# A recurrence layer whose centring moves into fp32 spreading products, its sums over heads into four 32-column tiles, its decays into PSUM by ScalarE

**Profile.** How to read it: one execution, slowest core, us unless ns; L and a number is a source line. 1 busy time by engine, 2 the same in 40 slices (tenths; PEclk the granted TensorE clock), 3 DMA queues, 4 the chain that set the end, 5 groups by cost and what they waited for, 6 DMA issues and landing times.

```text
span 114.8 us, 2657 instructions; the slowest of 8 cores (114.8 to 115.2 us)
## 1 busy us (share of the span) xinstructions
PE 104.4 (91%) x931; PEld 71.0 (62%) x934; DVE 87.4 (76%) x213; ACT 70.0 (61%) x217; POOL 47.6 (41%) x102
## 2 busy tenths in 40 slices
PE   5999987999999999999859997899988999889990
PEld 2456765667656666666537644667776798634980
DVE  0346884968887787997696599889799999588852
ACT  3034797988879897999797927262441226524830
POOL 0001066383536668489578000032989794000000
PEclk9999999999999999999999999999999999999999
DMA  2966798900000000000000000000000000000002
GB/s 61 274 170 167 314 342 282 293 14 6 0 3 6 0 0 3 6 0 0 9 0 0 0 6 0 0 0 0 0 3 6 0 0 0 0 0 0 0 0 91
DMA packets 1980, 5.89 MB, mean 51 GB/s; under 512 B 432, under 2 KB 1584, under 8 KB 1840
## 3 DMA queue, kind: packets, MB, share of 16 engines
q1 hardware_dynamic: 1680, 5.40, 15.1%
q10 hardware_dynamic: 288, 0.33, 1.0%
HBM read 5.47 MB, written 0.26 MB: 50 GB/s over the span
## 4 chain that ended last, share of the span: by engine, by line
PE 73%; DVE 14%; ACT 6%; issue 5%; DVEq 0%; ACTq 0%
PE psum L704 13%; PE psum L748 12%; PE psum L143 10%; PE psum L728 8%; PE psum L1384 3%; PE psum L684 3%; PE psum L674 3%; ACT probs L579 3%; DVE s L1062 3%; PE psum L1274 2%; PE psum L245 2%; DVE xj L983 2%; DVE a L1051 2%; PE psum L1455 2%; PE psum L1462 2%
## 5 line engine op out<-in xcount | busy, mean ns | idle before, releaser
L396 POOL TENSOR_SCALAR probs<-probs,recip 128x256 f32<-128x256 f32 x63 | 29.2, 482 | 21.9 <-DVE recip L468 21.8
L579 ACT ACTIVATE probs<-psum,neg_max 128x256 f32<-128x256 f32 x64 | 29.7, 479 | 0.0
L462 DVE TENSOR_REDUCE neg_max<-psum 128x4 f32<-128x1024 f32 x16 | 19.5, 1218 | 2.4 <-PE psum L704 2.4
L704 PE MATMUL psum<-cd,qq 64*128 64x256 f32 x128 | 17.9, 395 | 0.6 <-ACT probs L579 0.6
L748 PE MATMUL psum<-pT,z 128*64 128x256 f32 x128 | 17.2, 391 | 1.3 <-DVE pT L492 1.3
L748 PEld LDWEIGHTS psum<-pT,z 128*64 128x64 f32 x128 | 8.2, 136 | 9.3 <-issue 4.8
L728 PEld LDWEIGHTS psum<-ident,probs 64*128 64x128 f32 x256 | 9.5, 138 | 6.6 <-issue 6.1
L957 POOL TENSOR_TENSOR rs<-r,s 128x256 f32<-128x256 f32 x15 | 11.5, 776 | 4.7 <-ACT r L1185 2.2
L579 ACT ACTIVATION_READ_ACCUMULATOR probs<-psum,neg_max 128x1 f32 x64 | 13.5, 210 | 0.0
L704 PEld LDWEIGHTS psum<-cd,qq 64*128 64x128 f32 x128 | 12.0, 186 | 1.7 <-issue 0.7
L143 PE MATMUL psum<-idle 128*128 128x512 bf16 x37 | 11.6, 458 | 1.6 <-DVE idle L426 1.2
(11 more groups left out here) (146 smaller groups left out, 165.4 us busy)
## 6 DMA issues: line engine op xcount, KB each, us to landing
params_sb<-params_dram SPq DMA_DIRECT2D x1, 3888.0 KB, 15.0
cd<-ctx_dram SPq DMA_DIRECT2D x2, 256.0 KB, 5.7
params_sb<-params_dram SPq DMA_DIRECT2D x1, 322.5 KB, 6.4
params_sb<-params_dram ACTq DMA_DIRECT2D x1, 260.0 KB, 4.0
X<-x_dram SPq DMA_DIRECT2D x1, 256.0 KB, 3.3
out_dram<-X SPq DMA_DIRECT2D x2, 128.0 KB, 1.7
params_sb<-params_dram ACTq DMA_DIRECT2D x1, 65.0 KB, 3.1
state_sb<-state_dram SPq DMA_DIRECT2D x1, 32.0 KB, 1.8
```

What stands on the lines that cost most here:

```text
L396: nc.gpsimd.tensor_scalar(row, row, recip[:, s, n:n + 1], 1.0, ALU.mult, ALU.mult)\
L462: nc.vector.tensor_reduce(neg_max[:, g % 2, :], both_scores(g), mybir.AxisListType.X, ALU.max, negate=True)\
L579: nc.scalar.activation(probs[:, g % PROBS, h, q, :], scores(g, h)[:, q * C:(q + 1) * C], ACT.Exp, bias=neg_max[:, s, n:n + 1], accum_out=s ...
L704: ins = nc.tensor.matmul(scores(g, h)[:, q * C:(q + 1) * C], qq[HALF[h], m, v, q * P:(q + 1) * P], cd[HALF[h], m, :], start=True, stop=True)
```

**Old kernel.**

| what | before |
|---|---|
| device time, median of 3 runs | 117.85 us (117.45 to 118.25) |
| profiled execution's own time | 117.4 us |
| spans of the 8 cores in it | 114.8 to 115.2 us |
| granted TensorE clock | 0.996 to 1.0 of full speed |
| TensorE products busy | 104.4 us (91% of the span) |
| VectorE busy | 87.4 us (76%) |
| ScalarE busy | 70.0 us (61%) |
| GpSimd busy | 47.6 us (41%) |

**Computes.**

```python
def step(s, inp):                       # one token; 32 heads of 8 x 8
    k_l, v_l, w_l, r_l = inp
    a = k_l[..., :, None] * v_l[..., None, :]
    out = jnp.einsum('bhs,bhst->bht', r_l, faaaa * a + s)
    s_new = a + w_l[..., None] * s
    return (s_new, out)
_, outs = jax.lax.scan(step, s0, seq)
y = outs.transpose(1, 0, 2, 3)
gm = jnp.mean(y, axis=-1, keepdims=True)            # over the 8 values of a head
gv = jnp.mean((y - gm) ** 2, axis=-1, keepdims=True)
y = ((y - gm) * jax.lax.rsqrt(gv + EPS)).reshape(B, L, C) * gn_w + gn_b
x = x + y * g @ Wo.T
```

**Modification.** The spreading matrix now also subtracts an eighth of the head's sum, so the values that go into the scan are centred, and with them the initial state, which VectorE centres during the attention. The spread is one fp32 product from v itself; its halves, their residue on VectorE and the fp32r copy of the matrix on GpSimd go. The sum over a head's rows needs no centring any more: it has 32 output columns, and four steps write four different 32-row parts of `y[c]`; sums are issued in groups of four, and the ring of states has 8 places instead of 6. The output rows come in another order, which the weights packed on the host follow. ScalarE writes the decays straight into PSUM, where VectorE sets each sample's first factor to zero ahead of time. The gate's sum goes from VectorE to GpSimd, in two parts; VectorE copies the first half of k in ScalarE's stead. Some products between the steps change places and banks.

```diff
+    def decay(self, c):
+        return by_sample(self.banks[4 + c][:, T:2 * T])
...
-            if g > UNITS // 2 and g % 2:
-                per_unit = HS // (UNITS // 4)
-                first = (g - UNITS // 2) // 2 * per_unit
-                for t in range(first, first + per_unit):
-                    nc.gpsimd.tensor_copy(shared.spread[:, t, :], shared.par("spread", HS)[:, t, :])\
-                        .then_inc(shared.constants_ready, 1)
...
+            if g == UNITS // 2:
+
+                dve.wait_ge(loaded_state, 16)
+                nc.vector.tensor_reduce(shared.state_sum[:, :, :], shared.state.rearrange("p c t b -> p c b t"),
+                                        mybir.AxisListType.X, ALU.add).then_inc(shared.state_centred, 1)
+                dve.wait_ge(shared.state_centred, 1)
+                for c in range(CT):
+                    sums_of_heads = shared.state_sum[:, c, :].unsqueeze(1).broadcast_to((P, HS, B))
+                    nc.vector.scalar_tensor_tensor(shared.a[:, c * HS:(c + 1) * HS, :, 0], sums_of_heads, -1.0 / HS,
+                                                   shared.state[:, c, :, :], ALU.mult, ALU.add)\
+                        .then_inc(shared.state_centred, 1)
...
-        for m in (B - 2, B - 1):
-            for part in range(2):
-                add_residual(m, part)
+        for part in range(2):
+            add_residual(B - 2, part)
+        dve.wait_ge(pT_by_act, UNITS)
+        for c in range(CT):
+            nc.vector.memset(shared.decay(c)[:, :, 0:1], 0.0).then_inc(shared.decay_zeroed, 1)
+        for part in range(2):
+            add_residual(B - 1, part)
...
-    RING = 6
+    RING = 8
+    GROUP = 4
     LAG = 3
     VRING = 2
...
+        def add_token_g(c):
+            pool.wait_ge(S["mix_difference"], difference_count("g", None, c))
+            x = by_sample(xj[SRC["g"]][:, c, :])
+            nc.gpsimd.tensor_tensor(x, x, N1.xa[:, c, :, 1:L + 1], ALU.add).then_inc(S["g_mixed"], 1)
+
         for n, (c, t) in enumerate(STEPS):
             if n + 2 in KV_BY_POOL:
                 products_with_k(n + 2)
+            if n in (5, 6):
+                add_token_g(n - 5)
...
-        def v_low(c):
-            dve.wait_ge(S["v_high"], c + 1)
-            nc.vector.tensor_tensor(vlo[:, c, :], v_bank[c], vhi[:, c, :].bitcast(FP32), ALU.subtract)\
-                .then_inc(S["v_low"], 1)
+        def take_k():
+            dve.wait_ge(S["k_product"], 1)
+            nc.vector.tensor_copy(k[:, 0, :], k_bank[0]).then_inc(S["k_taken"], 1)
...
-        def place_decay(c):
-            dve.wait_ge(S["decay_ready"], c + 1)
-            dve.wait_ge(S["v_taken"], 1)
-            nc.vector.tensor_copy(decay_in_psum[c], wd[:, c, :, :]).then_inc(S["decay_placed"], 1)
...
-            factors = wd[:, c, :, :] if n == 0 else decay_in_psum[c]
+            factors = shared.decay(c)
...
-        v_low(0)
         for c in range(CT):
             mix_difference("r", c, None)
-        BETWEEN = {0: [lambda: place_decay(0)], 1: [lambda: mix_difference("g", 0, None)], 2: [lambda: mix_difference("g", 1, None)],
-                   3: [lambda: ruk(0)], 4: [lambda: v_low(1)], 5: [lambda: add_token("g", None)],
-                   6: [lambda: place_decay(1)], 7: [lambda: ruk(1)], 8: [lambda: own_part(0)], 13: [lambda: own_part(1)]}
+        take_k()
+        BETWEEN = {1: [lambda: mix_difference("g", 0, None)], 2: [lambda: mix_difference("g", 1, None)],
+                   3: [lambda: ruk(0)], 7: [lambda: ruk(1)], 9: [lambda: own_part(0)], 13: [lambda: own_part(1)]}
...
-            nc.scalar.activation(wd[:, c, :, 1:L], by_sample(we[:, c, :])[:, :, 0:L - 1], ACT.Exp, scale=-1.0)\
+            if c == 0:
+                act.wait_ge(shared.decay_zeroed, CT)
+            nc.scalar.activation(shared.decay(c)[:, :, 1:L], by_sample(we[:, c, :])[:, :, 0:L - 1], ACT.Exp, scale=-1.0)\
                 .then_inc(S["decay_ready"], 1)
...
-        take_high_v(0)
+        take("v", 0)
         decay(0)
-        take("k", 0)
-        take("v", 0)
         take("r", 0)
         copy_spread(3)
         take("k", 1)
-        take_high_v(1)
+        take("v", 1)
         copy_spread(6)
         decay(1)
         take("r", 1)
-        take("v", 1)
         copy_spread(9)
+        copy_spread(12)
         gate_tanh(0)
-        copy_spread(12)
         gate_tanh(1)
...
-            pe.wait_ge(S["v_low"], c + 1)
-            nc.tensor.matmul(spread_bank(n), shared.spread[:, t, :], vhi[:, c, :], start=True, stop=False)
-            nc.tensor.matmul(spread_bank(n), shared.spread[:, t, :], vlo[:, c, :], start=False, stop=True)\
+            pe.wait_ge(S["v_taken"], c + 1)
+            nc.tensor.matmul(spread_bank(n), spread[:, t, :], v1[:, c, :], start=True, stop=True)\
                 .then_inc(S["v_spread"], 1)
 
-        def sum_rs(n):
-            c, t = STEPS[n]
-            wait_rs(pe, n)
-            if n == 0:
+        def sum_rs(group):
+
+            for n in range(GROUP * group, GROUP * (group + 1)):
+                wait_rs(pe, n)
+            if group == 0:
 
                 pe.wait_ge(S["mix_difference"], difference_count("g", None))
-            nc.tensor.matmul(y[c], gather[:, t, :], rs[:, n % RING, :], start=t == 0, stop=t == HS - 1)\
-                .then_inc(S["rs_summed"], 1)
+            for n in range(GROUP * group, GROUP * (group + 1)):
+                c, t = STEPS[n]
+                rows = slice(32 * (t % GROUP), 32 * (t % GROUP + 1))
+                nc.tensor.matmul(y[c][rows], gather[:, t // GROUP, :], rs[:, n % RING, :],
+                                 start=t < GROUP, stop=t >= GROUP, skip_group_check=True)\
+                    .then_inc(S["rs_summed"], 1)
...
         BETWEEN = {0: [lambda: project("k", 1)], 2: [lambda: project("v", 1)], 3: [lambda: project_decay(1)],
-                   4: [lambda: project("r", 1)], 6: [lambda: sum_ruk(0)], 
-                   7: [lambda: project_gate(0)], 10: [lambda: sum_ruk(1), lambda: add_own(0)], 11: [lambda: project_gate(1)]}
+                   4: [lambda: project("r", 1)], 7: [lambda: sum_ruk(0)], 9: [lambda: project_gate(0)],
+                   10: [lambda: add_own(0)], 11: [lambda: sum_ruk(1)], 12: [lambda: project_gate(1)]}
         for n in range(NS):
             if n + VRING < NS:
                 spread_v(n + VRING)
             for between in BETWEEN.get(n, ()):
                 between()
-            if n >= LAG:
-                sum_rs(n - LAG)
+            if n >= LAG and (n - LAG) % GROUP == GROUP - 1:
+                sum_rs((n - LAG) // GROUP)
         variance(0)
         add_own(1)
-        for n in range(NS - LAG, NS):
-            sum_rs(n)
+        sum_rs(NS // GROUP - 1)
```

More of the change, by code:

```diff
@@ L46 @@
           *[(n, CT * C) for n in SQUARES],
-          ("ones8", P), ("mean8", P), ("centre8", P), ("spread", HS * P), ("gather", HS * P)]
+          ("ones8", P), ("mean8", P), ("centre8", P), ("spread", HS * P), ("gather", 2 * 32)]
 def offsets(fields):
@@ L125, in __init__ @@
         self.norm2 = Norm(sb, sem, "channel")
-        self.spread = sb("spread_fr", [P, HS, P], FR)
         self.gn_half = sb("gn_half", [P, 2, CT])
-        self.wd = sb("wd", [P, CT, B, L])
         self.a = sb("a", [P, CT * HS, B, L])
         self.xx = sb("xx", [P, CT, T])
+        self.state_sum = sb("state_sum", [P, CT, B])
         self.constants_ready = sem("constants_ready")
+        self.state_centred = sem("state_centred")
+        self.decay_zeroed = sem("decay_zeroed")
         self.low_input = sem("low_input")
         self.low_product = sem("low_product")
+    def decay(self, c):
+        return by_sample(self.banks[4 + c][:, T:2 * T])
     def par(self, name, *dims):
@@ L408, in gpsimd @@
                     .then_inc(shared.norm2.state_in, 1)
-                pool.wait_ge(loaded_state, 16)
-                nc.gpsimd.tensor_copy(shared.a[:, :, :, 0], shared.state.rearrange("p c t b -> p (c t) b"))\
-                    .then_inc(shared.constants_ready, 1)
-                nc.gpsimd.memset(shared.wd[:, :, :, 0:1], 0.0).then_inc(shared.constants_ready, 1)
                 pool.wait_ge(loaded_params, 16)
@@ L815, in rwkv @@
     par, banks, X, ident = shared.par, shared.banks, shared.X, shared.ident
-    N1, N2, wd, a = shared.norm1, shared.norm2, shared.wd, shared.a
+    N1, N2, a = shared.norm1, shared.norm2, shared.a
     ones8, mean8, centre8 = par("ones8"), par("mean8"), par("centre8")
-    gather = par("gather", HS)
+    spread, gather = par("spread", HS), par("gather", 2)
     maa_w1, maa_w2, maa_w2g = par("maa_w1", CT), par("maa_w2"), par("maa_w2g")
@@ L830, in rwkv @@
         sb(n, [P, CT, T]) for n in ("r", "k", "v1", "g", "uk", "own", "yd", "sq", "group_rstd"))
-    vhi, vlo = (sb(n, [P, CT, T], FR) for n in ("vhi", "vlo"))
-    RING = 6
+    RING = 8
+    GROUP = 4
     LAG = 3
@@ L844, in rwkv @@
              "decay_low", "decay_tanh", "decay_product", "decay_rate", "decay_ready", "k_product", "k_taken",
```

(78 more changed lines are left out.)

**Forecast.** TensorE was taken to set the recurrence's end, about 1.9 us behind VectorE's last scan. Last scan at 96.2, plus 0.45 and 0.7, ends the sums at about 97.4, 1.7 us earlier: 116.2 us, range 115.3 to 117.3.

**Outcome.** The kernel now needs 0.84% less time.

| what | before | after |
|---|---|---|
| device time, median of 20 runs each | 118.03 us | 117.06 us |
| ratio to before, with its 95% interval | 1 | 0.9916 (0.9895 to 0.9938) |
| TensorE products busy on the page | 104.4 us | 103.1 us |
| TensorE weight loads busy | 71.0 us | 67.1 us |

What follows compares the result with a forecast made beforehand.

Steps and rivals of the forecast that it cites:

- early wait: VectorE's wait for TensorE, 0.74 us at 81.15: stays and grows, because TensorE reaches that spread no sooner.
- The backlog of the sums: Behind the last scan: only the last product with r (0.45 us) and one group (0.7); sums end 1.7 us earlier.
- The step that the four tiles overlap: TensorE's sums in four column tiles overlap: 0.7 us per group of four, 2.8 in all, against 7.0 for sixteen sums.
- The way to a slower kernel: Tiles run one behind another, with 3.2 us of spreads on top: about 120.5 us; slower by over 1%, chance 0.08.
- The last scan: End of VectorE's scans in the recurrence: at 96.2 us instead of 97.1.
- What VectorE gains behind it: VectorE from the early wait on: 0.3 + 0.3 + 0.6 = 1.2 us go, GpSimd gives back about 0.3.
- The gate's sum on GpSimd: VectorE loses the gate's sum, 0.6 us of the work taken off; GpSimd's two more sums give back about 0.3.
- What was said to be hidden: The centring of the state in the attention hides in idle time; what follows the sums is unchanged.

**Why the prediction was right in direction and too large.**

**The main cause.** The kernel gained about 1.0 us (ratio 0.9916) because the sums over heads now run four at a time in 32-column tiles, so that one group of 0.73 us is left behind the last scan instead of the own part (each token's own term of the output) and three sums, one behind another, and because VectorE has 1.2 us of work less behind its early wait for the spread that its third product with k needs. The fp32 spreads took about 0.7 us of this back (0.38 at the early wait, two gaps of 0.15). With the sums as full products, one behind another, and all else kept, the kernel took 120.33 us, slower than before the change (ratio 1.0188). With the spread as one fp32r product, which leaves out the low half of v, it took 115.36 us (ratio 0.9789). The forecast gave a chance of 0.67 to a gain of over 1%, and 0.25 to a change within 1%, which is what came.

**The backlog of the sums: right.** The prediction read that TensorE ended the recurrence 1.9 us behind the last scan, and expected 0.45 us for the last product and 0.7 for a group, 1.15 in all. It measured 1.25 in TensorE's timeline, and 1.36 to the start of the squares, which began 1.94 us behind the last scan before. The step that the four tiles overlap was drawn from the attention's products in two column tiles, 0.27 us each where a lone one takes 0.44. A group took 0.64 us in TensorE's timeline, as full products 1.89, a factor of 2.95. The Trainium skill, page "TensorE: Matmul & The Clock Gate", section "Part 3: Packing small matmuls", has tiles of different columns run at once, with 2.38 times for three column tiles and 3.07 times for four row tiles of 512 columns; the trace agrees, for fp32 products of 256 columns.

**The way to a slower kernel: about the right price, by a sum that does not add up.** For tiles that run one behind another the prediction gave 120.5 us, and the kernel with full sums took 120.33 (1.0188 times the kernel before, or 2.2 us more, with an interval of 1.2 to 3.3). But its terms, 3.2 us of spreads on top of 117.85, make 121.05, so the closeness is in part luck. The recurrence with full sums was 2.27 us longer than before the change: 0.38 at the early wait, 0.89 up to the last scan, 1.00 behind it. The slower kernel did not come true because the tiles do overlap.

**The last scan: mis-sized; this step failed.** The prediction let the last scan end 0.9 us earlier. Counted from the first product with k, it came 0.25 us earlier. Two terms were off.

- The early wait. The prediction said that it stays and grows, because TensorE reaches the third spread no sooner. It took the place of that spread as unchanged, and it came 0.38 us later (4.20 us behind the first product with k instead of 3.82), since TensorE works without a pause there, and two more spreads, each 0.43 us as an fp32 product instead of 0.24 in two halves, lie between the two marks. With each spread as one fp32r product of 0.12 us the distance was 2.99 us. The sum of 3.2 us for the longer spreads was right as busy time (16 x 0.19 = 3.0 by the measured rows); the prediction set it against the shorter sums, as a balance over the whole recurrence. But the spreads are paid early, where VectorE waits, and the sums are saved late.
- What VectorE gains behind it. The prediction took off 1.2 us of work and gave 0.3 back for GpSimd, so 0.9. It measured 0.63. The wait for GpSimd's product was there: 0.24 us of idle time, and the scan behind it began 0.3 us later than it could have. Missing in the sum were two gaps of 0.15 us where a spread's bank comes free only one scan ahead of the product that needs it, and the fp32 product no longer fits into that scan; 1.2 less 0.3 and less 0.3 is the 0.6 that was measured. With the spread as one fp32r product both gaps were gone and this stretch was 0.25 us shorter.

**The gate's sum on GpSimd: right in kind.** Put back on VectorE alone, it made the last scan 0.60 us later. The prediction had 0.6 for the sum, less 0.3 for GpSimd's extra work; the wait for GpSimd did go, but a product on VectorE that ran 0.35 us longer beside GpSimd took its place.

**What was said to be hidden: right.** The first product with k began within 0.1 us of where it was (median core), so the centring of the state and the zeroing of the decays cost nothing that shows, and what follows the start of the squares took 16.0 us before and after.

**What stays open.** The share of the decays put in place by ScalarE and of the residues (0.3 us each on VectorE's timeline) was not run by itself; it follows from VectorE's rows only. Of the 0.86 us that a later projection of k gave at the early wait, 0.49 went, on balance, to products that ran longer beside GpSimd; why VectorE's instruction stretches in one case and GpSimd's in another was not settled. In both cases GpSimd's starts 0.06 to 0.08 us behind VectorE's in the timelines, and the same kernel shows both on different cores.

**To carry to other kernels.**

Balance an engine's work stage by stage: a product that gets longer at the head, where the next engine waits for it, is not paid by sums that get shorter at the tail. Sums that need few output rows can share the array in column tiles, and here about half of their worth (1.65 of 3.17 us) lay where a backlog was bare behind the last producer. Before a cheaper operand format is given up for fewer instructions, look at how long the buffer ahead of the product has been free when the product is needed: here the two spread banks came free one scan of 0.69 us ahead, enough for the short product and not for the long one.

**What the runs showed of the hardware.**

VectorE's product of k, u and r, with two operands in SBUF, took 0.46 to 0.49 us in the kernel before and on seven cores after. On the eighth core, and with the gate's sum put back on VectorE or k's projection moved, it took 0.68, 0.81 and 1.08, each time while GpSimd was working on products of its own. Where it took 0.46 to 0.49, GpSimd's product beside it mostly took 0.88 to 0.98 instead of 0.73. The Trainium skill, page "GPSIMD Engine Reference", section "1. Specifications", says that GpSimd shares its SBUF interfaces with VectorE and meets instructions with two SBUF inputs there; the rows agree with that, though no run here takes GpSimd's part away to show it.

With the spread as one fp32r product TensorE was less busy: 10.5 us of the 14 between 76 and 90 us on all cores (13.0 to 13.4 after the change), and 0.67 of the 2 us between 94 and 96, where the kernel after had all 2. On two of the eight cores the granted clock then fell to the lower of its two levels, 1.2 instead of 2.4 GHz, from 98 to 100 us; as means it was 0.90 to 0.92 from 90 to 99 us and 0.86 to 0.88 from 99 to 106. What follows the sums took 16.7 to 16.9 us there instead of 16.2. Core 3 of that run, by windows (window, its length, busy us of PE, PEld, DVE, ACT, POOL with their instructions, granted clock, DMA share, GB/s):

```profile
90.00:99.00 9.00, 7.16 (x47) 4.19 (x45) 7.84 (x19) 4.52 (x11) 4.39 (x7) 0.92 0.00 0
99.00:106.00 7.00, 7.00 (x34) 4.45 (x34) 5.48 (x17) 2.56 (x8) 0.00 (x0) 0.86 0.00 0
```

In each of the four executions of that kernel two to four cores had a mean clock of 0.985, with spans of up to 113.8 us where the shortest were 112.5. The kernel after, with its longer spreads, showed the full clock in the same windows on all cores. So a shorter TensorE stage may cost part of its gain in the clock; that the idle time is the cause is not shown, since the other six cores were as idle and kept the full clock up to 106 us.
